# One layout of sorted edges for both gather portions of a graph-and-LSTM kernel

## The diff under test

There is one layout of 830 tiles over all 40 chunks, sorted by place, and one record scratch. The first portion is now 14 chunks. A tile that these chunks fill is gathered in the first portion, up to 224 of them; every other tile, 606, is gathered place by place in the second. The counting gets quotas for both portions (until_1, until_2, step_1, step_2), and TensorE turns the compare with the tile numbers into a row number for each tile; GpSimd loads the records by these row numbers, where SyncE loaded them in stretches. The gather loop has 13 turns and 16 tiles behind it. The places are counted from half turn 1: the tiles of a half turn stand one half turn earlier in the list, the last half turn has no tiles and the one before it six. Of the twelve support steps that stood ahead of the one-hots (MID), eight now stand beside them.

```diff
 SUPERS = CHUNKS // 2
-PORTIONS = (10, 30)
+PORTIONS = (14, 26)
 BB = NB
 RANKED = 8192
 BLK = 32
 GRP = 2
 NPOS = GRP * BLK
 SIDE = 5
-TIL = tuple(-(-(EP * CC * n + NB * (P - 1)) // P) for n in PORTIONS)
-TFROM = (0, TIL[0])
-TILES = sum(TIL)
+TILES = (EP * CC * CHUNKS + NB * (P - 1)) // P
+FULL = -(-(EP * CC * PORTIONS[0] - NB * (P - 1)) // P)
+TIL = (FULL, TILES - FULL)
+TFROM = (0, FULL)
 TMAX = max(TIL)
-NBLK = tuple(t * P // BLK for t in TIL)
-RROWS = tuple(-(-(n + GRP * P) // P) * P for n in NBLK)
+RECS = tuple(-(-t // P) for t in TIL)
+RROWS = -(-(TILES * P // BLK + GRP * P) // P) * P
+LISTED = max(TILES, -(-(2 * EC + BB * CC) // 3))
 
 RING = 16
 HALF = 8
...
 PIECES = (0, 17, 34, NB)
 STORED = 4
-FORE, RANKING, MID, BESIDE = 8, 10, 12, 2
+FORE, RANKING, MID, BESIDE = 8, 10, 4, 2
 UNSCALED = 2 * STORED
 GUESS = 0x5F3759DF
-HALVES = TIL[1] // PACE
-ROWS_AT = {2: 3, 3: 7}
+HALVES = SEGL + LAG
+ENDING = HALVES // 2 - 1
+ROWS_AT = {2: 2, 3: 6}
+INDEX_AT = 400
 EPS = 1e-5
...
 
     sup_d = nc.dram_tensor("support_scratch", [N, D], f32).ap()
-    rec_d = [nc.dram_tensor(f"record_scratch{p}", [RROWS[p], 2 * BLK], f32).ap() for p in range(2)]
+    rec_d = nc.dram_tensor("record_scratch", [RROWS, 2 * BLK], f32).ap()
...
 
         M0 = PORTIONS[0] // 2
+
+        def first_tile(it, q):
+            return it * WIDE + (q * PACE - PACE)
+
+        def tiles_at(it, q):
+            return max(0, min(PACE, TIL[1] - first_tile(it, q))) if isinstance(it, int) else PACE
 
...
 
-            def load_records(p):
-                whole = TIL[p] // P
-                tiles = rec_d[p][0:NBLK[p], :].rearrange("(t b) k -> t (b k)", b=P // BLK)
-                sp.wait_ge(scat, scattered(sum(PORTIONS[:p + 1]) // 2))
-                sp.dma_start(rect[:, 0, :], tiles[0:P, :]).then_inc(rec_h, 16)
-                if whole > 1:
-                    sp.dma_start(rect[:, 1:whole, :], tiles[P:whole * P, :].rearrange("(j t) k -> t j k", t=P)
-                                 ).then_inc(rec_l, 16)
-                sp.dma_start(rect[0:TIL[p] - whole * P, whole, :], tiles[whole * P:TIL[p], :]).then_inc(rec_l, 16)
-
-            load_records(0)
             sp.wait_ge(unpacked, 2)
...
                         in_offset=bass.IndirectOffsetOnAxis(ap=stg_g[:, q, j:j + 1], axis=0)).then_inc(gat[s], 16)
 
-            halves = [-(-t // HALF) for t in TIL]
+            def load_records(p):
+                pool.wait_ge(table_t, 1)
+                pool.wait_ge(scat, scattered(sum(PORTIONS[:p + 1]) // 2))
+                if p > 0:
+                    pool.wait_ge(turned, 2)
+                pool.sem_inc(go, 1)
+                for j in range(RECS[p]):
+                    n, c = min(P, TIL[p] - j * P), p * RECS[0] + j
+                    pool.indirect_dma_start(
+                        out=rect[0:n, j, :], out_offset=None, in_=rec_tiles,
+                        in_offset=bass.IndirectOffsetOnAxis(ap=rec_row[0:n, c:c + 1], axis=0)
+                    ).then_inc(rec_h if j == 0 else rec_l, 16)
+
+            load_records(0)
+            whole = PORTIONS[1] // 2
+            staged = -(-TIL[0] // HALF)
             for q in range(2):
                 pool.wait_ge(st0[q], SUPPORT_STORES[q])
 
             def second_portion(m):
                 pool.wait_ge(gi_r, m - (M0 - 1))
-                add_blocks(1, m, 1, lambda g: stg_i[:, g:g + 1])
+                add_blocks(m, 1, lambda g: stg_i[:, g:g + 1])
 
             for q in range(2):
                 gather_half(0, q, q, HALF)
-            with pool.Fori(1, TIL[0] // RING) as it:
+            with pool.Fori(1, whole) as it:
                 for q in range(2):
                     gather_half(0, it * 2 + q, q, HALF)
                 second_portion(it + (M0 - 1))
-            whole = TIL[0] // RING
+            gather_half(0, whole * 2, 0, HALF)
             second_portion(whole + M0 - 1)
-            gather_half(0, whole * 2, 0, TIL[0] % RING)
+            gather_half(0, whole * 2 + 1, 1, TIL[0] - whole * RING - HALF)
+            load_records(1)
 
             def gather_place(it, q):
-                pool.wait_ge(gst, it * 2 + (halves[0] + q + 1))
+                pool.wait_ge(gst, it * 2 + (staged + q))
                 pool.sem_inc(go, 1)
-                for n in range(PACE):
+                for n in range(tiles_at(it, q)):
                     s = q * PACE + n
                     pool.indirect_dma_start(
                         out=ring[:, s, :], out_offset=None, in_=sup_d,
                         in_offset=bass.IndirectOffsetOnAxis(ap=stg_g[:, q, n:n + 1], axis=0)).then_inc(gat2[s], 16)
 
-            with pool.Fori(0, HALVES // 2) as it:
+            gather_place(0, 1)
+            with pool.Fori(1, ENDING) as it:
                 for q in range(2):
                     gather_place(it, q)
-            gather_place(HALVES // 2, 0)
+            for q in range(2):
+                gather_place(ENDING, q)
 
 
...
                 stage_values(K0 + q, q)
             act.wait_ge(where_r, 2)
-            with act.Fori(1, TIL[0] // RING) as it:
+            whole = PORTIONS[1] // 2
+            with act.Fori(1, whole) as it:
                 for q in range(2):
                     act.wait_ge(prod, it * RING + (q + 1) * HALF)
                     stage_gather(it * RING + q * HALF, q)
                     stage_values(it * 2 + (K0 + q), q)
                 copy_records(it + (M0 - 1))
                 stage_rows(it + (M0 - 1))
-            whole = TIL[0] // RING
             act.wait_ge(prod, whole * RING + HALF)
-            stage_gather(whole * RING, 0, TIL[0] % RING)
+            stage_gather(whole * RING, 0)
             copy_records(whole + M0 - 1)
             stage_rows(whole + M0 - 1)
+            act.wait_ge(prod, whole * RING + RING)
+            stage_gather(whole * RING + HALF, 1, TIL[0] - whole * RING - HALF)
 
             def take_input(j, q, x, free=None):
...
             link(V.tensor_scalar(first_p, block_no[0:CHUNKS, 0:1], split, None, ALU.is_lt))
-            link(V.tensor_scalar(same, iota[0:CHUNKS, 0:CHUNKS], split, first_p, ALU.is_lt, ALU.is_equal))
+            V.tensor_scalar(first, ones[0:CHUNKS, 0:CHUNKS], first_p, None, ALU.mult)
             V.tensor_tensor(half, both, before[0:CHUNKS, 0:CHUNKS], ALU.mult)
-            link(V.scalar_tensor_tensor(earlier, col_pair, my_pair, same, ALU.is_gt, ALU.mult))
+            V.memset(quota[:], 0.0)
+            link(V.tensor_scalar(earlier, col_pair, my_pair, None, ALU.is_gt))
 
             dve.wait_ge(load_e, 64)
-            dve.wait_ge(rec_zero, 32)
+            dve.wait_ge(rec_zero, 16)
...
+            until_1, until_2, step_1, step_2 = (quota[:, i, :] for i in range(4))
+            link(V.tensor_scalar(wi, bank[2][0:CHUNKS, P // 2:P // 2 + BB], 0.0, None, ALU.add))
+            link(V.tensor_scalar(wi, wi, 7, None, ALU.arith_shift_right))
+            link(V.tensor_copy(cnt, wi))
+            link(V.tensor_tensor_scan(runs_f, cnt, cnt, 0.0, ALU.add, ALU.bypass))
+            link(V.tensor_scalar(until_1[:, 0:NB], runs_f, float(TIL[0]), None, ALU.min))
+            V.tensor_tensor(until_2[:, 0:NB], ends, until_1[:, 0:NB], ALU.subtract)
+            V.tensor_copy(step_2[:, NB:NB + 1], until_1[:, 0:1])
+            V.tensor_copy(cnt[:, 0:1], until_1[:, 0:1])
+            link(V.tensor_tensor(cnt[:, 1:NB], until_1[:, 1:NB], until_1[:, 0:NB - 1], ALU.subtract))
+            V.tensor_copy(step_2[:, 0:NB - 1], cnt[:, 1:NB])
+            V.tensor_tensor(step_1[:, 0:NB], tiles_f, cnt, ALU.subtract).then_inc(ends_r, 1)
+
+            def rows(a):
+                return a[0:SEGS, :]
+
+            def moments_of_x(i):
+                dve.wait_ge(load_x[i], 32)
+                for b in range(PIECES[i], PIECES[i + 1]):
+                    V.bn_stats(stats[0:SEGS, b, :], x1[:, b, :])
+
+            moments_of_x(0)
             dve.wait_ge(ends_t, 1)
-            link(V.tensor_copy(ends_col[:], bank[3][0:NB, 0:2]))
+            link(V.tensor_copy(ends_col[:], bank[3][0:NB + 1, 0:8].rearrange("p (i e) -> p i e", e=2)[:, :, 0]))
             dve.wait_ge(load_t, 16)
             for p in range(2):
                 ins = V.tensor_scalar(tile_ge[:, TFROM[p]:TFROM[p] + TIL[p]], tile_iota[:, 0:TIL[p]],
                                       ends_col[:, p:p + 1], None, ALU.is_ge)
             ins.then_inc(ge_done, 1)
-
-            def rows(a):
-                return a[0:SEGS, :]
-
-            for i, loaded in enumerate(load_x):
-                dve.wait_ge(loaded, 32)
-                for b in range(PIECES[i], PIECES[i + 1]):
-                    V.bn_stats(stats[0:SEGS, b, :], x1[:, b, :])
+            moments_of_x(1)
+            moments_of_x(2)
             link(V.memset(pause[:, 0:1], 0.0))
             V.tensor_tensor(rows(var), stats[0:SEGS, :, 2], stats[0:SEGS, :, 5], ALU.add)
...
-            V.tensor_scalar(table_f[0:1, 0:512], bank[2][0:1, 0:512], float(SEGL - LEAD), float(D), ALU.add, ALU.mult)
```

(150 more changed lines are left out.)

8 lines of the change are left out of this document (3 added, 5 removed).

## The program it belongs to

```python
# x (6250, 256), src and dst (100000,), edge_weight (100000,)
support = einsum('ni,oi->no', layernorm(x), W_weight) + W_bias
x = x + segment_sum(support[dst] * edge_weight[:, None], src, num_segments=6250)
y = layernorm(x)                          # one LSTM over all 6250 rows as one sequence, 256 hidden
xp = y @ W_ih.T + b_ih + b_hh
for t in range(6250):
    i, f, g, o = split(xp[t] + h @ W_hh.T, 4)
    c = sigmoid(f) * c + sigmoid(i) * tanh(g)
    h = sigmoid(o) * tanh(c);  lstm_out[t] = h
w = argmax(lstm_out @ W_lin.T + b_lin) * lstm_out      # two logits
inc = cumsum(w);  prefix = inc - w;  suffix = inc[-1] - inc
out = x + 2 * lstm_out + prefix * fw_att + suffix * bw_att
```

## Baseline

| | us |
|---|---|
| median of three executions | 2353.31 (2349.97 to 2363.05) |
| profiled execution, its own time | 2348.98 |
| its span in the profile | 2347.2 |
| PE busy | 1644.0 (70%) |
| DVE busy | 1357.3 (58%) |
| POOL busy | 1165.3 (50%) |
| ACT busy | 549.5 (23%) |

### One profiled run, no edit

The page is one execution under the profiler, slowest core; times in us unless marked ns, Lnnn a source line. Parts: engine busy times, 40 slices in busy tenths (PEclk is TensorE's granted clock), DMA queues, the critical chain, the costliest instruction groups (busy, mean ns, idle before and its releaser), DMA issues.

```text
span 2347.2 us, 35645 instructions
## 1 busy us (share of the span) xinstructions
PE 1644.0 (70%) x9419; PEld 1363.3 (58%) x9419; DVE 1357.3 (58%) x4075; ACT 549.5 (23%) x1902; POOL 1165.3 (50%) x1235
## 2 busy tenths in 40 slices
PE   5686666766764566667767667667667667799994
PEld 3375455555552355556555556556556555689994
DVE  8997687778863444444444444444444444456666
ACT  1121000000000022222222222222122222477772
POOL 0377556566645534444544444444444444108884
PEclk9898788788885777777777777877777877899997
DMA  6112222322222222322222322222322222344444
GB/s 170 35 43 61 64 69 72 101 79 74 72 59 86 77 76 77 103 78 76 87 78 78 103 78 76 85 80 76 103 79 76 85 80 76 112 125 122 119 123 137
DMA packets 68094, 202.43 MB, mean 86 GB/s; under 512 B 22385, under 2 KB 24646, under 8 KB 67173
## 3 DMA queue, kind: packets, MB, share of 16 engines
q0 software_dynamic: 48048, 116.84, 17.9%
q1 hardware_dynamic: 20000, 85.04, 11.5%
HBM read 160.49 MB, written 41.17 MB: 86 GB/s over the span
## 4 chain that ended last, share of the span: by engine, by line
PE 50%; issue 20%; DVE 17%; another core or an unknown queue 8%; DVEq 3%; ACT 1%; DMA 0%; POOL 0%; SPq 0%; ACTq 0%
PE bank L1640 14%; PE bank L1672 9%; PE bank L1666 8%; PE bank L1659 8%; PE bank L1597 5%; PE bank L1564 4%; DVE big_a L1023 3%; DVE big_a L1019 2%; DVEq L1081 2%; DVE big_b L1078 2%; PE bank L1648 1%; DVE big_c L1072 1%; DVE big_c L1021 1%; DVE listed L962 1%
## 5 line engine op out<-in xcount | busy, mean ns | idle before, releaser
L542 POOL DMA_INDIRECT big_a<-support_scratch,stg_g x636 | 602.5, 947 | 699.4 <-ACT stg_g L622 521.1
L1078 DVE TENSOR_TENSOR big_b<-big_b,bank 125x256 f32 x881 | 366.1, 415 | 667.8 <-remote 417.7
L1640 PE MATMUL bank<-big_a,big_c 128*125 128x256 f32 x1272 | 474.7, 480 | 122.4 <-issue 91.3
L1666 PE MATMUL bank<-big_c 128*128 128x125 f32 x1600 | 276.0, 297 | 279.5 <-issue 263.5
L1666 PEld LDWEIGHTS bank<-big_c 128*128 128x128 f32 x1600 | 245.0, 207 | 306.5 <-issue 276.8
L1640 PEld LDWEIGHTS bank<-big_a,big_c 128*125 128x125 f32 x1272 | 258.7, 238 | 204.2 <-issue 180.0
L1072 DVE TENSOR_SCALAR big_c<-consts_sb,listed 128x125 f32<-128x125 f32 x881 | 307.2, 349 | 80.9 <-issue 52.7
L515 POOL DMA_INDIRECT big_a<-support_scratch,stg_g x245 | 233.5, 953 | 177.1 <-ACT stg_g L622 108.4
L1597 PE MATMUL bank<-big_a,big_c 128*125 128x256 f32 x490 | 169.8, 481 | 146.7 <-issue 89.5
L1672 PE MATMUL bank<-big_c 128*128 128x125 f32 x2048 | 256.8, 280 | 4.6 <-DVE big_c L1230 4.6
L1672 PEld LDWEIGHTS bank<-big_c 128*128 128x128 f32 x2048 | 241.3, 191 | 15.5 <-issue 7.2
(11 more groups left out here) (244 smaller groups left out, 1884.9 us busy)
## 6 DMA issues: line engine op xcount, KB each, us to landing
big_c<-gate_input_scratch SPq DMA_DIRECT2D x64, 508.0 KB
gate_input_scratch<-pr SPq DMA_DIRECT2D x25, 1016.0 KB
big_a<-support_scratch,stg_g POOLq DMA_INDIRECT x881
support_scratch<-pr SPq DMA_DIRECT2D x12, 448.0 KB
big_b<-in_x SPq DMA_DIRECT2D x2, 1904.0 KB
out<-big_a SPq DMA_DIRECT2D x2, 1456.0 KB
big_b<-in_x SPq DMA_DIRECT2D x1, 1792.0 KB
out<-big_a SPq DMA_DIRECT2D x1, 1344.0 KB
```

The lines of the kernel that those rows point to most:

```text
L542: pool.indirect_dma_start(out=ring[:, s, :], out_offset=None, in_=sup_d, in_offset=bass.IndirectOffsetOnAxis(ap=stg_g[:, q, n:n + 1], axis ...
L1078: V.tensor_tensor(at, at, bank[4 + s % PSR][0:SEGS, 0:D], ALU.add).then_inc(added, 1)
L1640: mm(bank[4 + s % PSR][0:SEGS, 0:D], oneh[:, s % HOTS, 0:SEGS], ring[:, s, :], start=True, stop=True).then_inc(prod, 1)
L1666: return mm(bank[b + x][:, c * SEGS:(c + 1) * SEGS], w_hh[:, k, g:g + P], h_s[:, q, k, :], start=False, stop=True, skip_group_check=True)
```

## Measured

The kernel now needs 3.9% less time.

The changed kernel takes 2264.31 us (2255.39 to 2272.84, ten runs), the kernel before 2357.56 us (2347.33 to 2363.18, ten runs) beside it: ratio 0.9611, 95% interval 0.9587 to 0.9635, 93 us between the medians. 54 us and at most 75 us were forecast. The profiled execution took 2271.18 us, near the upper end of the ten, where the one profiled before, 2348.98 us, lies near the lower end of its ten; the span is 2269.4 us, 77.8 us under the span before.

A forecast was written before the change was run, and what follows sets the result against it. VectorE was taken to bound the first permutations, no engine the places, each stretch waiting for the one before. Terms +32, -62, +6, -16, -12, -6 and +4 us (early counting) sum to -54 us: 2299 us, range 2278 to 2324.

The forecast's parts named there:

- the length of the steady half turn: In the places: 96 gathers in eight halves take 200 us, 25 us a half, with no term for a change.
- the end of the places: Last two halves of the places: without tiles -12 us, with six tiles -6 us; -18 us forecast together.
- The half turn without tiles: Last half of the places: keeps 32 matmuls, 9.5 us of TensorE, and waits, some 13 us by estimate: -12 us.
- the one with six tiles: The half before the last in the places, left with six tiles: -6 us.
- The first half turn: Start of the places: one half without scaling goes, twelve gathers at 1.33 us, -16 us.
- The stretches ahead of the places: Everything up to the first place gather, first permutations and gather loop included: -20 us forecast.
- Four more chunks in the first permutations: First permutations, where VectorE sets the pace: four chunks move in at 8.1 us each, +32 us.
- The gather loop: First gather loop: loses two of fifteen turns, at 31.1 us for two chunks and sixteen tiles: -62 us.
- What stands behind the loop: Behind the gather loop: sixteen tiles in place of five, eleven more at 1.33 us, partly overlapped: +6 us.
- The forecast way to a slower kernel: In the places: waits grow by 1.4 us in about 48 halves, 67 us, to about 2366 us; chance 0.04 slower.

## Review

### Why the prediction was wrong

The direction was right: fewer tiles make the kernel faster, here by 3.9% (2357.56 to 2264.31 us). The forecast of 2299 us, and 2278 us at the least, was too slow.

**The main cause of the gain** is that the places, where tiles are gathered one place at a time while the LSTM starts, got shorter: by 67 of the 78 us between the two profiled spans. The list of 830 tiles in place of 881 takes a half turn off their start (-14.8 us) and gathers out of their end (-29 us), and the table of tile offsets happens to start at a better address (-21 us).

- *The step that failed: the length of the steady half turn.* The sum had no term for it, which is to say 25 us before and after; only a way for it to grow was named. But it fell from 25.16 to 24.67 us, 43 times. VectorE loads six tile offsets into registers twice in a half turn; the first portion's 245 tiles had put these loads at odd words, 1.41 us each, and its 224 tiles put every other one at a multiple of 16 bytes, 0.81 us. With the second portion's part of the table shifted by one word the changed kernel went back to 0.9705 of the kernel before, from 0.9611 and, on another chip, 0.9627; with three unused words in its table alone the old kernel took 2311.45 us in place of 2330.56 us (0.9917, 0.9891 to 0.9944). So some 18 to 22 us of the 93 us have nothing to do with tiles or chunks. At 0.9705 the changed kernel would have taken some 2288 us beside the 2357.56 us, inside the forecast range: an estimate across two chips, by which the time would have stayed in the range without the better address. The rows of busy time can't show it, as register loads don't count as busy; the view of the line that loads them does.
- *The step that was mis-sized: the end of the places, -18 us forecast, -29 us measured.* The half turn without tiles was priced at 13 us of TensorE's work and waits in place of 25, the one with six tiles at 6 us less. The three intervals there went from 24.7, 26.1 and 12.8 us to 14.5, 9.1 and 10.8 us. The estimate kept waits that go with the gathers. While GpSimd's gathers run, TensorE's matmuls come up to 2.1 us apart, and a half turn lasts about as long as the issue of its gathers, 1.25 us each, and 9.6 us more: with six gathers in place of twelve and all matmuls and sums kept, a half turn took 17.07 us in place of 24.67. With the eighteen missing gathers put back into the end, and no matmul or sum with them, the same three intervals grew by 18.9 us and the kernel took 2261.05 us in place of 2240.05 us. That is some two thirds of the gain at the end (18.9 of 29 us); whether the rest is the work of the missing tiles or chance stays open.
- *The first half turn, -16 us forecast, was near:* -14.8 us, 1.23 us for each of the twelve gathers.
- *The stretches ahead of the places, -20 us forecast:* -11.5 us in the first pair of profiles, -29.8 us between the two kernels with padded tables, on one chip (first place gather at 716.6 and at 686.8 us). Four more chunks in the first permutations cost the +32 us that were forecast: their last one-hots start 33.7 us later, of which 1.9 us are the later start. The gather loop, forecast to lose 62 us with two of its turns, lost 53.9 us in the one pair and 68.2 us in the other: a turn took 31.1 us before and 32.1 us after in the first, 31.4 and 31.3 us in the second. What stands behind the loop grew by 8.7 and 4.6 us, where 6 were forecast. So the forecast lies between the two pairs, and that it does is in part luck; why the turns scatter stays open.
- *The range* allowed for errors of the terms in the sum and for none in what was left out of it. The profiled pair shows 78 us and the medians 93 us, as one of the faster executions was profiled before the change (2348.98 us of 2347.33 to 2363.18 us) and one of the slower ones after it (2271.18 us of 2255.39 to 2272.84 us); in which stretch the other 15 us lie, no trace tells.

The forecast way to a slower kernel, half turns 1.4 us longer, didn't come: they got 0.49 us shorter.

### What to carry to other kernels

Where a transfer queue that GpSimd feeds runs beside a loop, price an iteration by the number of its transfers first: halving the gathers took 7.6 us off a 24.7 us half turn, while the rows of busy time had shown GpSimd busy for 90 of 200 us and TensorE for 135. Before a size is changed that moves a table's start, look at how its readers' loads are aligned; three words of padding were worth 0.8% here. And when a list gets shorter, look at both its ends: at the end of this one a loop paced by its gathers gave back 29 us, where the work of its last tiles had been priced at 18.

### What the runs showed of the hardware

A load of VectorE's registers from a table in SBUF takes a time that hangs on the start: eight words from a multiple of 32 bytes of the table's start, as in the gather loop, 0.60 us (594 to 603 ns for twelve loads between 520 and 700 us in the kernel after); six words from a multiple of 16 bytes 0.81 us; six words from 4, 8 or 12 bytes past it 1.41 us, and now and then up to 3.6 us. The Trainium skill, page "DMA: Bandwidth & Descriptors", section "Latency and other measured facts", gives a floor of about 600 ns for such a load; the eight-word loads of this trace agree, and the six-word loads lie above it.

In the steady half turns TensorE issues matmuls only 0.7 to 2.1 us apart for stretches that lie between some 7 us after the first of twelve gathers starts and some 2 to 3 us behind the last one's issue; now and then they are up to 4.6 us apart. That gathers bring it on is shown by the runs with fewer and with more of them (7.6 us off a half turn, 18.9 us more at the end); by which way, no run here tells.
